# A hybrid convolution, attention and expert kernel: sums by tile, another buffer for expert blocks, earlier and differently divided counts

### What is the reference?

```python
# attention
qkvg = x @ W_qkvg + b_qkvg
q, k, v, g = jnp.split(qkvg, 4, axis=-1)
attn_scores = jax.nn.softmax(jnp.einsum('bnd,bmd->bnm', q, k) * scale, axis=-1)
gw = jax.nn.softmax(g @ W_gp / T, axis=-1)
gw = jnp.einsum('bng,bmg->bnm', gw, gw)
mask = keep_top_values(gw, KEEP_RATIO)          # 204 of 1024 in each row
attn_weights = attn_scores * mask
attn_weights = attn_weights / (attn_weights.sum(axis=-1, keepdims=True) + 1e-08)
attn_out = jnp.einsum('bnm,bmd->bnd', attn_weights, v)
...
# experts
topk_vals, topk_idx = jax.lax.top_k(probs, TOP_K)
...
h = jax.nn.gelu(jnp.einsum('bsd,edh->ebsh', x, w1) + b1[:, None, None, :], approximate=False)
y = jnp.einsum('ebsh,ehd->ebsd', h, w2) + b2[:, None, None, :]
out = jnp.einsum('bse,ebsd->bsd', masked, y)
```

### Which lines change?

The change has four parts. The four blocks in flight lie in the buffer of the normalised tokens (xn) and not in X2; loads of the first two are issued ahead of the transposes that make the next rows, once TensorE has read xn. GpSimd weights and adds the gathered rows tile by tile. VectorE's first round waits for each tile's gate rows by itself. ScalarE counts five tiles in rounds three and four, and VectorE three; round four stands before expert step 14.

```diff
-ACT_TILES = TILES // 2
-COUNTS_BEFORE = {6: 0, 9: 1, 12: 2, 15: 3}
+COUNTS_BEFORE = {6: 0, 9: 1, 12: 2, 14: 3}
+ROUND_TILES = (4, 4, 5, 5)
...
-        blocks_x, blocks_x1 = ([X[:, k, :].rearrange("p (r n) -> p r n", r=4) for k in range(4)] for X in (X2, X1))
+        blocks_x = [place(xnf, 512 * k, 512).bitcast(F16).rearrange("p (r n) -> p r n", r=4) for k in range(4)]
+        blocks_x1 = [X1[:, k, :].rearrange("p (r n) -> p r n", r=4) for k in range(4)]
...
-            def move_blocks(f, newest):
+            def first_blocks(f, newest):
                 sp.wait_ge(s.scattered, 16 * PICKS * TILES * (f + 1))
-                sp.wait_ge(s.rows_made, 16 * 4 * (newest + 1))
-                sp.wait_ge(s.router_done, newest + 1)
+                sp.wait_ge(s.x2t_done, 4 * (newest + 1))
+                sp.wait_ge(s.xt_done, 4 * (newest + 2))
                 if f >= 1:
                     sp.wait_ge(s.f1_done, STEPS * f)
-                for b in range(4):
+                for b in range(2):
+                    load_block(f, b)
+
+            def move_blocks(f, newest):
+                for b in range(2, 4):
                     load_block(f, b)
...
+                if i >= 2:
+                    first_blocks(i - 2, i - 1)
                 make_rows(i - 1)
                 if i >= 2:
                     move_blocks(i - 2, i - 1)
...
             def count_round(i, r):
                 act.wait_ge(s.thr_ready, SHARED * i + r + 1)
-                for m in range(ACT_TILES):
-                    done = ACT_TILES * (SHARED * i + r) + m
+                for m in range(ROUND_TILES[r]):
+                    done = sum(ROUND_TILES) * i + sum(ROUND_TILES[:r]) + m
...
-                    weight = gates_of[:, TILES * k:TILES * (k + 1)].unsqueeze(2).to_broadcast([128, TILES, CH])
-                    g.tensor_tensor(dst, dst, weight, ALU.mult)
+                    for n in range(TILES):
+                        weight = gates_of[:, TILES * k + n:TILES * k + n + 1].to_broadcast([128, CH])
+                        g.tensor_tensor(dst[:, n, :], dst[:, n, :], weight, ALU.mult)
                     pool.drain()
-                    last = g.tensor_tensor(y[:, :, :], y[:, :, :], dst, ALU.add)
+                    for n in range(TILES):
+                        last = g.tensor_tensor(y[:, n, :], y[:, n, :], dst[:, n, :], ALU.add)
                     pool.drain()
...
             def search(i):
-                dve.wait_ge(s.gw_ready, TILES * (i + 1))
                 for r in range(SHARED):
-                    for n in range(TILES - ACT_TILES):
+                    for n in range(TILES - ROUND_TILES[r]):
+                        if r == 0:
+                            dve.wait_ge(s.gw_ready, TILES * i + n + 1)
                         count(n)
                     next_round(i, r)
```

More of the change, by code:

```diff
@@ L224, in build @@
         short = sb("short", [128, TILES])
-        nthr = sb("nthr", [128, ACT_TILES])
-        sgn = sb("sgn", [128, ACT_TILES])
+        nthr = sb("nthr", [128, max(ROUND_TILES)])
+        sgn = sb("sgn", [128, max(ROUND_TILES)])
         over, under_ = (sb(n, [128, 2, TILES], I32) for n in ("over", "under_"))
@@ L1191, in count_round @@
                 act.wait_ge(s.thr_ready, SHARED * i + r + 1)
-                for m in range(ACT_TILES):
-                    done = ACT_TILES * (SHARED * i + r) + m
+                for m in range(ROUND_TILES[r]):
+                    done = sum(ROUND_TILES) * i + sum(ROUND_TILES[:r]) + m
                     if r > 0 or m > 0:
                         act.wait_ge(s.act_counted, done)
-                    n = TILES - ACT_TILES + m
+                    n = TILES - ROUND_TILES[r] + m
                     a(junk[1], gw[:, n, :], ACT.Sign, bias=nthr[:, m:m + 1],
@@ L1919, in tokens_and_gates @@
                 settled(v.memset(high_end[:, 1, :], 0.0))
-                v.tensor_scalar(nthr[:, :], thr[:, TILES - ACT_TILES:TILES], -1.0, None, ALU.mult).then_inc(s.thr_ready, 1)
+                k = ROUND_TILES[0]
+                v.tensor_scalar(nthr[:, 0:k], thr[:, TILES - k:TILES], -1.0, None, ALU.mult).then_inc(s.thr_ready, 1)
             def search_update(r):
@@ L1948, in next_round @@
             def next_round(i, r):
-                dve.wait_ge(s.act_counted, ACT_TILES * (SHARED * i + r + 1))
-                settled(v.tensor_scalar(cnt[:, TILES - ACT_TILES:TILES], sgn[:, :], 0.5, 0.5 * TOK, ALU.mult, ALU.add))
+                k = ROUND_TILES[r]
+                dve.wait_ge(s.act_counted, sum(ROUND_TILES) * i + sum(ROUND_TILES[:r + 1]))
+                settled(v.tensor_scalar(cnt[:, TILES - k:TILES], sgn[:, 0:k], 0.5, 0.5 * TOK, ALU.mult, ALU.add))
                 search_update(r)
                 if r + 1 < SHARED:
-                    v.tensor_scalar(nthr[:, :], thr[:, TILES - ACT_TILES:TILES], -1.0, None, ALU.mult).then_inc(s.thr_ready, 1)
+                    k = ROUND_TILES[r + 1]
+                    v.tensor_scalar(nthr[:, 0:k], thr[:, TILES - k:TILES], -1.0, None, ALU.mult).then_inc(s.thr_ready, 1)
                 else:
```

### What did one profiled run look like?

How to read it: one execution, slowest core, us unless ns; L and a number is a source line. 1 busy time by engine, 2 the same in 40 slices (tenths; PEclk the granted TensorE clock), 3 DMA queues, 4 the chain that set the end, 5 groups by cost and what they waited for, 6 DMA issues and landing times.

```text
span 3316.6 us, 69844 instructions
## 1 busy us (share of the span) xinstructions
PE 2543.2 (77%) x21920; PEld 2013.5 (61%) x21920; DVE 2499.0 (75%) x5814; ACT 1813.7 (55%) x3547; POOL 1623.5 (49%) x1554
## 2 busy tenths in 40 slices
PE   1551728878888887888688897878888888889786
PEld 1431516756666675767567676757676666767676
DVE  5558887787878788888778787888888787878413
ACT  4232425638374665748374755647483847556454
POOL 0010212646656465656456464656565564646462
PEclk9665868989989898989899998989898998989888
DMA  9102202223141423232141413232322414132333
GB/s 223 34 21 103 64 15 69 65 68 78 41 107 43 94 64 81 67 84 68 38 113 36 104 56 86 66 80 69 85 68 67 88 33 106 54 76 66 76 93 78
DMA packets 358250, 242.58 MB, mean 73 GB/s; under 512 B 276641, under 2 KB 329665, under 8 KB 356674
## 3 DMA queue, kind: packets, MB, share of 16 engines
q1 hardware_dynamic: 322496, 171.45, 22.0%
q0 software_dynamic: 24576, 58.75, 5.6%
q10 hardware_dynamic: 10754, 7.00, 0.9%
HBM read 70.78 MB, written 103.42 MB: 53 GB/s over the span
## 4 chain that ended last, share of the span: by engine, by line
issue 29%; POOL 27%; PE 24%; DVE 7%; POOLq 5%; ACT 3%; DMA 2%; DVEq 1%; ACTq 1%; SPq 0%
POOL h_lo L1349 9%; POOL xs_dram L1372 6%; PE PS L699 3%; PE PS L698 3%; PE PS L700 3%; POOL h L1391 3%; POOL rows L1391 3%; POOLq L1400 2%; PE PS L659 2%; PE PS L660 2%; PE PS L663 2%; PE PS L661 2%; PE PS L662 2%; POOL rstd L1344 2%; POOLq L1398 2%
## 5 line engine op out<-in xcount | busy, mean ns | idle before, releaser
L1349 POOL TENSOR_TENSOR h_lo<-h,h_hi 128x512 f16<-128x512 f32 x495 | 623.9, 1272 | 478.4 <-ACT h_hi L1205 470.3
L1214 ACT ACTIVATE h<-PS,b_block 128x256 f32<-128x256 f32 x990 | 420.7, 484 | 258.1 <-PE PS L663 246.8
L1945 DVE TENSOR_SCALAR_CACHE_REDUCE scr<-gw,PS 128x1024 f16<-128x1024 f32 x384 | 492.2, 1282 | 83.6 <-ACT gw L1181 54.6
L699 PE MATMUL PS<-W2hl,h_hi 128*128 x2112 | 535.3, 253 | 0.0
L698 PE MATMUL PS<-W2hl,h_hi 128*128 x2112 | 534.5, 253 | 0.0
L700 PE MATMUL PS<-W2hl,h_lo 128*128 x2112 | 533.7, 253 | 0.0
L1269 ACT CAST WT<-PS 128x512 f16<-128x512 f32 x256 | 137.6, 589 | 458.3 <-PE PS L894 458.3
L659 PE MATMUL PS<-X,W1hi 128*128 128x256 f16 x1056 | 295.7, 280 | 54.0 <-DMA X<-xs_dram 51.5
L906 PE MATMUL PS<-V,WT 128*128 128x192 f16 x1024 | 263.7, 258 | 95.7 <-issue 90.4
L1205 ACT CAST h_hi<-h 128x512 f16<-128x512 f32 x528 | 316.4, 645 | 0.0
L1197 ACT ACTIVATE scr<-gw,nthr 128x1024 f16<-128x1024 f32 x256 | 295.8, 1155 | 22.4 <-DVE nthr L1954 16.2
(11 more groups left out here) (418 smaller groups left out, 7067.6 us busy)
## 6 DMA issues: line engine op xcount, KB each, us to landing
ys_dram<-y_rows SPq DMA_DIRECT2D x176, 192.0 KB, 2.3
res_dram<-t SPq DMA_DIRECT2D x15, 768.0 KB, 6.5
y<-res_dram SPq DMA_DIRECT2D x14, 768.0 KB, 8.9
x_main<-x SPq DMA_DIRECT2D x16, 512.0 KB, 4.0
out<-o_main SPq DMA_DIRECT2D x15, 512.0 KB, 3.0
gw<-x SPq DMA_DIRECT2D x8, 768.0 KB, 8.3
xs_dram<-rows SPq DMA_DIRECT2D x5, 1024.0 KB, 8.9
rem<-x SPq DMA_DIRECT2D x16, 256.0 KB, 4.3
```

What stands on the lines that cost most here:

```text
L699: mm(o, h_hi[:, b % 2, j // 2, tok], w_lo, start=False, stop=False)
L1214: last = a(h32[:, p % 4, m], PS[:, up_bank(p, early), m], ACT.Gelu, bias=biases[:, b, j:j + 1], scale=1.0 / (S_X * S_W))
L1349: g.tensor_tensor(h_lo[:, b % 2, c, :], h32[:, p % 4, :], h_hi[:, b % 2, c, :], ALU.subtract).then_inc(s.h_lo_done, 1)
L1945: settled(v.tensor_scalar(junk[0], gw[:, n, :], thr[:, n:n + 1], None, ALU.is_ge, ALU.add, accum_out=cnt[:, n:n + 1]))
```

### How fast was the old version?

| | |
|---|---|
| Time, median of 3 | 3315.94 us |
| Profiled execution, time / span | 3318.58 / 3316.6 us |
| Busy: TensorE, VectorE, ScalarE, GpSimd | 2543.2, 2499.0, 1813.7, 1623.5 us |
| Granted TensorE clock, mean | 0.894 |
| TensorE idle ahead of the first product of an expert step | 54.0 us, of it 51.5 for the block's DMA |

### What happened to the run time?

Slower: a run takes 1.8% more time than it did.

The changed kernel takes 3381.49 us (median of 4 runs, 3374.94 to 3387.95) against 3317.99 us of the kernel before in the same comparison: a ratio of 1.0184, with a 95% interval of 1.0148 to 1.022, or some 63 us more. The forecast was 3301 us.

What follows compares the result with a forecast made beforehand. It took 13 images of about 194 us, bounded by TensorE's wait for the first expert block and ScalarE's counts in the search. From 3316 us, less 35 for the loads, plus 20 for the counts: about 3301 us, range 3278 to 3326.

Steps and rivals of the forecast that it cites:

- the counts on ScalarE: In the search, ScalarE's longer rounds three and four were to lose 1.4 us x 14, 20 us.
- the place of round four: In the search, the expert step moved behind round four was to hold up the next down block by about 1.3 us.
- the fifth tile: In search rounds three and four, it was to cost ScalarE 1.15 us and the reading, about 1.27 us, in each.
- The earlier block loads: Before the first expert block, loads landing near 1667 were to end most of TensorE's wait: 2.4 to 3.0 us x 13, about 35 us.
- Off the path: GpSimd's 32 short sums for four long ones were to take perhaps 3 us more, with 18.5 us idle after them.
- Counting early in round one: In the search's first round, it was to gain nothing, as ScalarE sets the later rounds.

### Why was the prediction wrong?

**The main cause: the counts on ScalarE, mis-sized by more than four times.** ScalarE counts for the search in four rounds, between the steps of the experts. The change gave it five tiles instead of four in rounds three and four, and moved round four from before step 15 to before step 14. The prediction put these longer rounds at 1.4 us an image, 20 us in all. The changed kernel's expert part (from "rows may be scattered" to "results may be gathered") is 6.85 us longer in the mean of 14 images, 96 us. With four tiles in every round and round four back before step 15, and the rest of the change kept, the kernel took 3289.29 us, 92 us less than the change and 1% less than the kernel before. With the counts' edits alone in the kernel before it took 3436.46 us, 119 us more; 80 of them lie in the expert part, and most of the others in attention, of which more below.

**Where that step failed, first half: the place of round four.** It was said that the step moved behind the round would hold up the next block's down products (the second layer of the expert) by about as much as one tile, 1.3 us. But a block's down products need all three of its steps. Moved from before step 15 to before step 14, the round stands inside the fifth block and no longer between two blocks: the last step waits for five whole counts, and in the image looked at the down products begin 42.0 us after the scatter is ready where it was 35.0. TensorE stands for 7.76 us instead of 2.27, its granted clock falls to 0.50, and from there it has work without a gap for 15 us, so most of the delay is kept. The place alone, with four tiles, cost 48 us (3337.45 against 3289.29).

**Second half: the fifth tile.** That each costs ScalarE 1.27 us was right, and so was it that, with both edits, round four would end 1.3 us later against the scatter (1.4 measured). It was also seen that VectorE already waited for ScalarE in round three, 1.88 us: the tile went to the engine that others waited for, and the wait grew to 4.59 us. What was missed is that the expert steps behind the rounds come later by both tiles, not one. With round four at its old place and five tiles, the down products of the fifth block came 1.3 us later and those of the sixth 2.6 us. Five tiles alone cost 54 us there (3343.5 against 3289.29). Of these, 44 lie in the expert parts, 3.2 us an image in the mean, of which the 2.6 us are traced; some 7 lie ahead of the first of them, and what causes these was not looked into.

**The earlier block loads: the wait went, and less than half of the gain arrived.** It was said that TensorE's wait for the blocks heads the work that leads to the gates, so that 2.4 to 3.0 us an image, 35 us in all, would come back. The wait of 51.5 us is all but gone, and with the new buffer alone the square root that ends the gates' statistics came 2.7 us earlier, counted from the last subtraction for V ahead of it (11.4 us instead of 14.1). But the rows were ready to be scattered only 1.1 us earlier, some 14 us in 13 images, and VectorE's wait for the gate rows ahead of the search grew from 54.6 to 98.6 us. TensorE's low granted clock has moved: in three windows of 4 us behind that subtraction it was 0.72, 0.80 and 0.99 before, with the wait for the block in the first, and 1.00, 1.00 and 0.58 with the new buffer alone, where ScalarE waits 3.3 us for TensorE at the end of the third. In the two images of the changed kernel in which it stayed at 1.00 throughout, the rows were ready after 19.0 us, and after 20.2 to 20.3 in the others. That the clock is what took the gain rests on these two images.

The kernel with the buffer and the sums by tile took 3292.13 us, 26 us less than before, but that is not the loads' alone: in its profile some 18 us of the gain lie between the gather and the next norm's root, where the sums run. No run has the short sums with the old buffer, so what the loads are worth beside them is open. And the buffer alone made the kernel slower, 3346.29 us, which leads to the last step.

**"Off the path" was wrong for the sums.** They were judged by GpSimd's time alone: 3 us more, covered by 18.5 us of idle time. Two things failed. The idle time was read in an image in which VectorE had an exact extraction to do (it is also the image of 194 us that was taken for the period; most take 180 to 186). The next image has 5.88 us, the short sums end 6.8 us later, and VectorE now waits for GpSimd's root. And the sums act on VectorE while they run: beside a long multiplication a mask took 4.38 us instead of 1.28. By the section "SBUF: two separate sides" of the Trainium skill's page "SBUF — State Buffer", a VectorE instruction with two SBUF inputs contends with a GpSimd instruction that reads SBUF, and whoever starts first keeps the shared ports for its whole instruction. The trace agrees that VectorE is held: the mask ended 1.1 us after GpSimd's 2.76 us instruction did. It differs on who was first: by its records the mask had begun 0.5 us before that instruction. With the new buffer, whether the sums were long or by tile made 54 us (3346.29 against 3292.13).

Long sums hold VectorE in the kernel before as well, by some 6 us in a usual image, but there the root comes 47 us after the gather. It comes 4 us later where the hold falls on an earlier mask of 4.39 us: in two such images before, and in nearly all with the buffer alone or the counts alone. That a shift of the other stages moves the mask there is an inference, and why this hold costs more than the later ones is open. Counting early in round one brought nothing measurable, as forecast: with it the kernel took 3289.29 us, without it 3292.13.

The forecast of 3301 us came from a sum with a gain of 35 us, where all parts but the counts brought 26 to 32 and the loads only a part of that, and with a loss of 20 us, about a fifth of what was measured.

### What carries over to other kernels?

Work that is slipped between the steps of another engine's pipeline belongs at the seams of what that pipeline consumes: before moving it by one step, look up which consumer needs the step that now comes behind it, and charge the whole insertion, not the difference in length. Don't give more work to the engine for which the others already wait, follow a gain to the end of its stage, and read slack from a usual iteration. And two engines off each other's chain of waits can still hold each other by their instructions' length: many short ones took 6.8 us more here, and with the new buffer still made the kernel faster.

### What was unexpected of the hardware?

A VectorE step on two columns, some 0.15 to 0.3 us elsewhere, took 3.25 us, and a mask of 1.28 us took 4.38, each beside one long GpSimd instruction of 3.42 and 2.76 us; with the same sums in instructions of 0.6 to 0.7 us in the kernel with the new buffer and the sums by tile, the masks beside them took 1.4 to 1.8 us in the usual images. TensorE, after 7.76 us of idle time, showed a granted clock of 0.66 over 5 us in which it was busy throughout, and 1.00 only after that: the wait made the work behind it slower too.
